# Token rows of y and the router's logits from one run of matmuls against the identity with the router's columns beside it

## The edit

The router's weights and the identity now lie side by side in one tile, as [identity, router] for the first feature tile and [router, identity] for the second. For each token tile, matmuls with `yT` stationary and this tile moving write token rows of y and, between their two halves, the summed logits into one bank: bank 1 for token tile 0, bank 0 for token tile 1. Both are issued in iteration 10. VectorE clamps the logits from each bank; ScalarE then copies the rows from each bank and releases it.

```diff
-        wr_sb = sb_attention("wr_sb", [P, C, NE])
+        ident_wr = sb_attention("ident_wr", [P, C, P + NE])
...
-                sp.dma_start(wr_sb[:, :, :], wr.rearrange("(c p) e -> p c e", p=P)).then_inc(wr_in, 16)
+                for c in range(C):
+                    sp.dma_start(ident_wr[:, c, (1 - c) * P:(1 - c) * P + NE], wr[c * P:(c + 1) * P, :]).then_inc(wr_in, 16)
...
             def ev_y(t, p):
-                b = BANK["y"]
                 act.wait_ge(y_out, (t * 16).value)
-                act.wait_ge(filled[b], uses("y", t).value)
-                act.activation(y_tok[:, :, :], gen3[b], ACT.Copy).then_inc(drained[b], 1)
+                act.wait_ge(lg_ready, (t + 1).value)
+                for c, use in enumerate(("lg", "y")):
+                    b = BANK[use]
+                    act.activation(y_tok[:, c, :].rearrange("p (k n) -> p k n", k=C),
+                                   gen[b][:, 0:C * (P + NE)].rearrange("p (k n) -> p k n", k=C)[:, :, 0:P], ACT.Copy)\
+                        .then_inc(drained[b], 1)
...
+            for c in range(C):
+                dve.tensor_copy(ident_wr[:, c, c * NE:c * NE + P], ident[:, :]).then_inc(ident_copied, 1)
...
             def choose(t, p):
-                b = BANK["lg"]
-                dve.wait_ge(filled[b], uses("lg", t).value)
-                dve.tensor_scalar(lg[:, :, :], gen[b][:, 0:C * NE].rearrange("p (c e) -> p c e", c=C), CLAMP, -CLAMP,
-                                  ALU.min, ALU.max).then_inc(drained[b], 1)
+                for c, use in enumerate(("lg", "y")):
+                    b = BANK[use]
+                    dve.wait_ge(filled[b], uses(use, t).value)
+                    ins = dve.tensor_scalar(lg[:, c, :], gen[b][:, P:P + NE], CLAMP, -CLAMP, ALU.min, ALU.max)
+                ins.then_inc(lg_ready, 1)
...
             def d_y(t, p):
-                b = begin("y", t)
+
+                banks_of = begin("lg", t), begin("y", t)
                 pe.wait_ge(drained[BANK["w"]], uses("w", t).value)
-                transposes(gen3[b], yT).then_inc(filled[b], 1)
-
-            def d_lg(t, p):
-                b = begin("lg", t)
-                pe.wait_ge(drained[BANK["w"]], uses("w", t).value)
-                for c in range(C):
+                for c, b in enumerate(banks_of):
                     for k in range(C):
-                        ins = pe.matmul(gen[b][:, c * NE:(c + 1) * NE], yT[:, k, c * P:(c + 1) * P], wr_sb[:, k, :],
-                                        start=(k == 0), stop=(k == C - 1))
-                ins.then_inc(filled[b], 1)
+                        ins = pe.matmul(gen[b][:, k * P:k * P + P + NE], yT[:, k, c * P:(c + 1) * P], ident_wr[:, k, :],
+                                        start=(k == 0), stop=(k == C - 1), skip_group_check=True)
+                    ins.then_inc(filled[b], 1)
...
                     if i == 10 and has(s, -1):
-                        d_lg(s - 1, 1 - p)
-                    if i == 11 and has(s, -1):
                         d_y(s - 1, 1 - p)
                     if i == 12 and has(s, 0):
                         d_u(s, p)
```

More of the change, by code:

```diff
@@ L283, in adaln_moe @@
         ident_ready = sem("ident_ready")
+        ident_copied = sem("ident_copied")
+        lg_ready = sem("lg_ready")
         rows_ready = sem("rows_ready")
@@ L1065, in choose @@
             def choose(t, p):
-                b = BANK["lg"]
-                dve.wait_ge(filled[b], uses("lg", t).value)
-                dve.tensor_scalar(lg[:, :, :], gen[b][:, 0:C * NE].rearrange("p (c e) -> p c e", c=C), CLAMP, -CLAMP,
-                                  ALU.min, ALU.max).then_inc(drained[b], 1)
+                for c, use in enumerate(("lg", "y")):
[3 more added lines that the diff above has]
+                ins.then_inc(lg_ready, 1)
             def choose_top(t, p):
-                b = BANK["lg"]
-                met = ahead(dve, uses("lg", t))
+                met = ahead(dve, t + 1)
                 dve.wait_ge(const_ready, CONSTANTS)
-                dve.wait_ge(drained[b], met)
+                dve.wait_ge(lg_ready, met)
                 for c in range(C):
@@ L1542, in pro @@
                     scores(Count(0), 0, h)
-                pe.wait_ge(wr_in, 16)
+                pe.wait_ge(wr_in, 32)
+                pe.wait_ge(ident_copied, 2)
                 max_t(Count(0), 0)
```

## The computation

```python
def _L0_cond_ref(x, q_weight, k_weight, v_weight, w_weight, u_weight, styles, num_heads):
    ...
    out = jnp.einsum('bhqk,bhkd->bhqd', attn, v).transpose(0, 2, 1, 3).reshape(B, S, H)
    out = jnp.einsum('bsh,oh->bso', out, w_weight) * w_dc[:, None, :]
    skip = jnp.einsum('bsh,oh->bso', skip, u_weight) * u_dc[:, None, :]
    return out + skip                                    # y, (32, 256, 256)

def _L0_ffn_ref(x, Wr, W1, W3, W2):                      # x is y here
    ...
    xf = x.reshape(T, D)
    logits = jnp.clip(xf @ Wr, -CLAMP, CLAMP)            # 8 experts
    top_v, top_i = jax.lax.top_k(logits, K)              # K = 2
    ...                                                  # experts of the chosen tokens, added back
x = x + _L0_ffn_ref(_L0_cond_ref(x, ..., cond_2048, 16), Wr, W1, W3, W2)
```

## Baseline

| | before |
|---|---|
| median of 3 runs | 2171.53 us (2165.82 to 2173.53) |
| profiled execution, its time | 2163.85 us |
| profiled execution, its span | 2162.1 us |
| TensorE busy over the span | 2055.8 us (95%) |
| VectorE busy | 1628.9 us (75%) |
| ScalarE busy | 1286.3 us (59%) |
| share of TensorE in the chain that ended last | 86% |
| mean granted TensorE clock | 0.986 |

### One profiled run, no edit

The page is one execution under the profiler, slowest core; times in us unless marked ns, Lnnn a source line. Parts: engine busy times, 40 slices in busy tenths (PEclk is TensorE's granted clock), DMA queues, the critical chain, the costliest instruction groups (busy, mean ns, idle before and its releaser), DMA issues.

```text
span 2162.1 us, 50611 instructions
## 1 busy us (share of the span) xinstructions
PE 2055.8 (95%) x17460; PEld 1844.0 (85%) x17460; DVE 1628.9 (75%) x3322; ACT 1286.3 (59%) x2170; POOL 947.0 (44%) x914
## 2 busy tenths in 40 slices
PE   5899999999999998599999999999999999999998
PEld 4577777777777776499999999999999999999998
DVE  6788888888888886487777777777777777777775
ACT  2465656556665566366666666666666666666664
POOL 3233333433334341364455555554555444555552
PEclk8899999999999999799999999999999999999999
DMA  3466566655655653221412422314214133132210
GB/s 112 127 135 125 130 130 132 127 135 133 131 124 134 131 123 117 74 36 26 141 29 35 139 32 51 118 31 138 38 27 144 29 85 85 29 89 77 31 20 3
DMA packets 150558, 192.10 MB, mean 89 GB/s; under 512 B 35528, under 2 KB 131406, under 8 KB 148464
## 3 DMA queue, kind: packets, MB, share of 16 engines
q1 hardware_dynamic: 106752, 110.23, 22.4%
q0 software_dynamic: 43760, 81.27, 15.3%
HBM read 306.40 MB, written 60.85 MB: 170 GB/s over the span
## 4 chain that ended last, share of the span: by engine, by line
PE 86%; DVE 5%; ACT 3%; issue 3%; DMA 1%; SPq 1%; POOL 0%; DVEq 0%; ACTq 0%; POOLq 0%
PE bank L1407 21%; PE bank L1409 21%; PE bank L1408 21%; PE bank L1475 6%; PE bank L1414 6%; PE bank L1463 3%; PE bank L1446 3%; DVE mx L1017 2%; PE bank L1402 2%; PE bank L1593 1%; PE bank L1512 1%; DMA kst<-parts_rows 1%; ACT probs L778 1%; DVE xT_lo L1001 1%; PE bank L1485 1%
## 5 line engine op out<-in xcount | busy, mean ns | idle before, releaser
L1407 PE MATMUL bank<-xeT_hi,w_lo 128*128 128x256 f32 x2272 | 641.9, 283 | 2.4 <-DVE xeT_lo L1269 1.5
L1409 PE MATMUL bank<-xeT_hi,w_hi 128*128 128x256 f32 x2272 | 641.6, 282 | 0.0
L1408 PE MATMUL bank<-xeT_lo,w_hi 128*128 128x256 f32 x2272 | 641.1, 282 | 0.0
L1263 DVE TENSOR_TENSOR w_lo<-w_raw,w_hi 128x1024 fp32r<-128x1024 f32 x426 | 513.7, 1221 | 150.0 <-ACT w_hi L832 140.3
L832 ACT ACTIVATE w_hi<-w_raw 128x1024 fp32r<-128x1024 f32 x426 | 439.5, 1050 | 0.0
L1407 PEld LDWEIGHTS bank<-xeT_hi,w_lo 128*128 128x128 f32 x2272 | 432.2, 190 | 3.0 <-issue 1.9
L1408 PEld LDWEIGHTS bank<-xeT_lo,w_hi 128*128 128x128 f32 x2272 | 432.1, 190 | 0.0
L1409 PEld LDWEIGHTS bank<-xeT_hi,w_hi 128*128 128x128 f32 x2272 | 432.1, 190 | 0.0
L778 ACT ACTIVATE probs<-bank 128x512 f32<-128x512 f32 x512 | 297.4, 605 | 218.2 <-PE bank L1463 217.9
L1017 DVE TENSOR_REDUCE mx<-bank 128x2 f32<-128x512 f32 x512 | 342.9, 688 | 63.7 <-PE bank L1446 48.4
L1407 PE MATMUL bank<-w_hi,hid_lo 128*128 128x256 f32 x1136 | 326.4, 287 | 0.0
(11 more groups left out here) (174 smaller groups left out, 3476.3 us busy)
## 6 DMA issues: line engine op xcount, KB each, us to landing
kst<-parts_rows SPq DMA_DIRECT2D x384, 64.0 KB, 2.6
parts_rows<-qparts SPq DMA_DIRECT2D x32, 384.0 KB, 3.2
parts_rows<-kparts SPq DMA_DIRECT2D x32, 384.0 KB, 2.7
qst<-parts_rows SPq DMA_DIRECT2D x64, 192.0 KB, 3.0
x_tok<-in_x SPq DMA_DIRECT2D x32, 256.0 KB, 5.2
out_x<-x_tok SPq DMA_DIRECT2D x32, 256.0 KB
qst<-parts_rows SPq DMA_DIRECT2D x64, 128.0 KB, 3.1
y_rows<-y_tok SPq DMA_DIRECT2D x32, 256.0 KB, 2.2
```

The costliest lines, as they stand in the source:

```text
L1263: dve.tensor_tensor(piece(w_lo[b], n), piece(w_raw[b], n), piece(w_hi[b], n), ALU.subtract)\
L1407: pe.matmul(dst, st_lo, mv_hi, start=start, stop=False)
L1408: pe.matmul(dst, st_hi, mv_lo, start=False, stop=False)
L1409: return pe.matmul(dst, st_hi, mv_hi, start=False, stop=stop)
```

## On the chip

New time over old: 1.0058, so slower.

| | before | after |
|---|---|---|
| median | 2170.22 us (2165.82 to 2173.53, 4 runs) | 2183.06 us (2180.96 to 2183.75, 4 runs) |
| span of the profiled execution | 2162.1 us | 2181.2 us |
| TensorE busy over the span | 2055.8 us (95%) | 2055.0 us (94%) |
| mean granted TensorE clock | 0.986 | 0.985 |

The kernel became slower: the ratio of after to before is 1.0058, with a 95% interval of 1.0042 to 1.0075.

A forecast was written before the change was run, and what follows sets the result against it. TensorE was taken to set the pace in attention; a net loss of about 0.45 us in 31 slots, 14 us, after the merged run's 0.33 us gain, led to 2185 us, 8 in 10 between 2171 and 2195.

The forecast's parts named there:

- TensorE sets the pace, so a lengthening of its run is paid in each slot.: Between 100 and 890 us TensorE is busy 738.30 of 790 us; lengthening its run per slot is paid about 32 times.
- The merged run costs about 0.92 us in place of 1.25 us.: Per slot, router records (0.81 us) and transposes (0.44 us) become one run of about 0.92 us; TensorE alone gains 0.33 us.
- The copy comes behind the exponential.: In ScalarE's order, the exponential begins at 409.97, the copy of y at 410.46, and bank 1 is free at 410.88.
- TensorE waits some 0.8 us, a net loss of about 0.45 us a slot.: Before the u projection: TensorE is ready at 410.21, u begins near 411.0; net loss 14 us in 31 slots.
- The loss is hardly made good later.: After the u projection's wait: the 14 us loss largely stays, as the waits that follow start from TensorE.
- The expert stage is not touched.: After 890 us: the change does not touch the expert stage; no time was put on it.
- If ScalarE reached the copy early, the gain of 0.33 us would stand and the kernel would end at 2161 us.: Other side: early copy or later waits swallowing the stall keep 0.33 us in 32 slots, ending at 2161 us; faster 0.12.

## Afterwards

### Why the prediction was right

The prediction was 2185 us (2171 to 2195), slower; measured were 2183.06 us against 2170.22 us of the kernel before. The main cause of the loss is that bank 1, which the u projection (the one with `wu_T`) needs next, is now freed by ScalarE's copy of y, and that copy stands behind an exponential in ScalarE's list. TensorE waited for it in 31 slots, 16.4 us in all. Two runs show it from both sides. With a wait for ScalarE's copy of y, and nothing else, added to the kernel before, the time was 2185.05 us against 2166.93 us. With the copy put ahead of the exponential in the changed kernel, and nothing else, it was 2162.06 us.

Point by point:

- *TensorE sets the pace, so a lengthening of its run is paid in each slot.* Right. The path from the merged run (the matmuls that now write rows of y and logits together) to the u projection grew by 0.48 us in the slot read, 14.9 us in 31 slots; the medians moved by 12.8 us, and by 16.1 us against the later 13 runs of the kernel before.
- *The merged run costs about 0.92 us in place of 1.25 us.* Right: its eight weight loads and the next one stand 0.92 us apart. Start to start its matmul records of 136 columns stand 116 ns apart ((1.09 - 0.28) / 7, 0.28 us being the length of one), and the weight loads of the router's run of 8 columns 111 ns ((0.97 - 0.19) / 7), so the rows of y ride along for little.
- *The copy comes behind the exponential.* Right, to a few hundredths: the exponential was to begin 1.56 us after the start of the merged run and began 1.57 us after it (417.47 - 415.90); the copy 2.05 us, and it was 2.06 us. Both clamps of the logits were done at 417.20 and ScalarE was idle until 417.47, so it could have copied at once, and with the order turned it did, 0.03 us after the clamp. The Trainium skill, page "PSUM — Partial Sum Buffer", section "Engine vs sequencer instructions", says that ScalarE's queue is strictly first in, first out; the trace agrees, with those 0.27 us of an idle engine whose next copy was ready.
- *TensorE waits some 0.8 us, a net loss of about 0.45 us a slot.* Right: 0.80 us idle ahead of the u projection's weight load, and 0.48 us net. The copy of the first half of y, which frees bank 1, was put at 0.42 us and took 0.39 us.
- *The loss is hardly made good later.* Right, and a little worse in the profiled executions: the 31 slots grew by 16.1 us, 0.52 us a slot. Waits of the scores for their stacked rows and for VectorE's maxima rose from 4.2 to 7.1 us as well; whether they make up the rest, and why they rose, wasn't tried, and one profile each can't tell it from chance.
- *The expert stage is not touched.* Its work isn't, but in the profiles the way from the last run to the end took 1286.3 us in place of 1283.5 us. In the 12 us from that run on, with attention drained and TensorE busy 2.35 us (1.72 us before), the granted clock was 0.50, the lower of its two levels, against 0.63 before, and the merged run there took 2.15 us against 1.09 us in the slot read. The prediction has no term for this, and one profile each can't tell it from chance.
- *If ScalarE reached the copy early, the gain of 0.33 us would stand and the kernel would end at 2161 us.* That is what the run with the copy first did, at 2162.06 us. Against the kernel before in the same runs, though, the gain is 4.9 us (ratio 0.9977, 0.9968 to 0.9987) and not 10.5 us: from the run to the u projection 0.25 us were left of the 0.33 us a slot, as the copy still came 0.07 us late. That is 7.1 us in 31 slots, and in the profile with the copy first the way from the first run to the last is indeed 7.7 us shorter than before (767.5 us). But there the kernel is 1.5 us longer ahead of the first run and 2.5 us longer behind the last, where the granted clock was 0.50 again; whether the change has a part in these 4 us is open.

What the runs showed to be wrong was a later belief, not in the prediction: that moving the u projection one iteration later would take the wait away for nothing. Moved so, the changed kernel took 2178.73 us, and the kernel before with the same move 2179.80 us: in its old place the projection also covers a reduction of VectorE in the changed kernel (without it, a wait of 0.41 us 30 times), and ScalarE reads it out of the way of the exponentials (after the move, TensorE waits 10 us for those in either kernel).

### What to carry to other kernels

When two results are put into one bank, ask which engine now frees that bank, where that step stands in the engine's list, and who is next to use the bank: a saving of 0.33 us of matmuls was lost here to a wait of 0.80 us for a copy. The repair may be a matter of order alone: an engine that sits idle in front of a long instruction can do the short one that frees a bank first. And before an instruction of the busiest engine is moved to dodge a wait, look at what its present place covers.

### What was not expected of the hardware

- The weight load's idle time and the matmul's differ for the same wait: 0.80 against 0.52 us in the changed kernel, 0.65 against 0.37 us with the wait alone. The weight loads' idle time fits the cost: 0.80 us less the 0.33 us of the merged run's gain is 0.47 us, and the path grew by 0.48 us in that slot; with the wait alone it grew by 0.64 us. The totals of the matmuls' waits (16.4 and 10.5 us) understate what was lost, as they leave out the time in which earlier matmuls still drain.
- An f32 matmul of 136 columns costs hardly more than one of 8 here. Each of its records has a weight load of its own, and start to start it is 111 ns with 8 columns and 116 ns with 136, but 216 ns with 256 (u's eight records, 1.89 us less the 0.38 us of one, over seven). From 136 to 256 columns that is (216 - 116) / 120 = 0.83 ns a column, so 111 ns would cover some 130 columns; this is an estimate, and no width between 8 and 136 was tried.
